# A state-space scan kernel: items reordered with channel groups innermost, a sixth readout on GpSimd, and the logarithm's correction moved to ScalarE and TensorE

## Chip, core and metric

One core of a Trainium2 chip runs the whole program. The metric is the device time of one launch in microseconds (us), from the first to the last instruction with what lies around them. Engines: TensorE (PE; its weight loads are PEld), VectorE (DVE), ScalarE (ACT), GpSimd (POOL), and SyncE (SP), whose queue issues most DMAs here.

## The reference

Two blocks on x of shape (4, 256, 24, 24). Each is a Mamba mixer and then a feed-forward layer with experts, each behind a normalisation and with a residual. The change lies in the mixer alone. A pixel shuffle by 2 makes 4 sequences of 2304 tokens and 64 channels, with one global token ahead of them.

```python
def mamba_block(seq, in_proj_w, conv_w, conv_b, x_proj_w, dt_proj_w, dt_proj_b, A_log, D, out_proj_w):
    u, z = jnp.split(jnp.einsum('bld,ed->ble', seq, in_proj_w), 2, axis=-1)
    up = jnp.pad(u, ((0, 0), (D_CONV - 1, 0), (0, 0)))
    u = jax.nn.silu(sum((up[:, k:k + L, :] * conv_w[:, k] for k in range(D_CONV))) + conv_b)
    dt, Bm, Cm = jnp.split(jnp.einsum('bld,ed->ble', u, x_proj_w), [DT_RANK, DT_RANK + D_STATE], axis=-1)
    dt = jax.nn.softplus(jnp.einsum('blr,dr->bld', dt, dt_proj_w) + dt_proj_b)
    A = -jnp.exp(A_log)
    def step(h, inputs):
        dt_t, B_t, C_t, u_t = inputs
        h = jnp.exp(dt_t[:, :, None] * A) * h + (dt_t * u_t)[:, :, None] * B_t[:, None, :]
        return (h, jnp.einsum('bdn,bn->bd', h, C_t))
    _, ys = jax.lax.scan(step, h0, xs)
    y = (ys.transpose(1, 0, 2) + u * D) * jax.nn.silu(z)
    return jnp.einsum('bld,ed->ble', y, out_proj_w)
```

There are 128 inner channels d and 16 states n. Everything is float32. The expert layers (top 2 of 8 with a shared expert; top 1 of 8 with a capacity) are not touched by the change.

## The kernel before

**Tiling.** `phase_mamba(l)` runs once for each block. A sequence is cut into 5 chunks of TC = 462 tokens, so there are NCH = 20 chunks a block. The 128 channels x 16 states of a chunk are 16 items of 128 partitions x 462 tokens: an item joins one of 4 channel groups (32 channels) with one of 4 state groups (4 states). Before, item i has channel group i // 4 and state group i % 4.

**An item's path.** ScalarE writes the decay exp(dt·A) into a PSUM bank (L630). GpSimd multiplies the rows dt·u and B to `dbu`, which has four buffers (L702). VectorE scans along the tokens (L813), in place in the bank, or, for an item in ON_POOL, from bank 4 into the SBUF buffer `last` (L810). The readout multiplies the states by the rows of C: on VectorE (L798, behind a copy of the last column as carry, L794) or, for items in ON_POOL, on GpSimd (L697). TensorE sums the products over states into `ysum` with a column selector (L512, L517), in the order SUM_ORDER. VectorE gates the finished chunk (L774) two items into the next one.

**Banks and slots.** Neighbouring items on VectorE form pairs. A pair is scanned as two instructions and read out as one, `read_out`, if its two state groups lie side by side (`at_once`). Pairs take PSUM banks 0-1 and 2-3 in turn, so the decays of a pair wait for the readout two pairs back (`hc_ready`). All items in ON_POOL share bank 4, and a decay there waits for the scan that used it last (`scan_done`). ScalarE issues in program order.

**Rows.** `rep` holds a chunk's rows of dt, dt·u, B and C, replicated over partitions, in two halves. SP stores the short rows to DRAM and loads them back replicated (`store_dt`, `replicate_dt`, `store_bc`, `replicate_bc`), 3.8 MB a chunk, in program order on one queue.

**Preparing a chunk.** While chunk k is scanned, chunk k + 2 is prepared on the side, at places written out by hand as item numbers (AT_...): u and z matmuls (`prep_u`, `prep_z`, one chunk sooner still), SiLU on ScalarE (`prep_silu`, behind item 3), the dt and B, C matmuls, then softplus as relu(v) + ln(1 + exp(-|v|)) + (e - ((1 + e) - 1)), e = exp(-|v|). The bracket at the end is the part of e that 1 + e rounds away. ScalarE does Abs, Relu and Exp (`prep_exp`, behind item 6), 1 + e (`prep_one`, 7), and the logarithm (`prep_ln`, 12); VectorE makes the remainder (`prep_rr`, L726, behind item 8); TensorE adds the three parts in PSUM (`prep_add`); ScalarE copies the sum out (`prep_dd`, 15), and GpSimd multiplies it by u (L660) at the end of the chunk. SiLU and the logarithm each need another activation table than the decays' Exp, so each is enclosed by two ACT_TABLE_LOADs.

## Time and profile before

| | |
|---|---|
| median of 3 runs | 1927.8 us (1924.62 to 1931.02) |
| the profiled execution | 1925.49 us, its span 1923.7 us |
| busy in the span | PE 1617.1, DVE 1250.0, POOL 1158.8, ACT 1012.7, PEld 995.0 us |
| DMA | 312.93 MB, mean 163 GB/s |
| mean granted TensorE clock | 0.926 |

The mean shares say little, since stages with different limits follow one another: a scan stage in each block (from about 73 to 572 us and from 1089 to 1588 us), and projections, routing and experts between and behind them. A row of a group of instructions gives the sum of their busy times and the mean of one; a row of the timeline gives the start, the time taken, and in brackets how long the engine was idle before it and what ended that.

### The profile page before, as it was taken

What the parts mean: (1) busy time and instruction counts of PE and PEld (TensorE: products, weight loads), DVE (VectorE), ACT (ScalarE), POOL (GpSimd) and SP (SyncE); (2) the same over time, 40 slices, a digit from 0 to 9 for tenths busy, and PEclk for the clock granted to TensorE, in tenths of its full rate; (3) what the DMA queues carried; (4) which work ended last, traced back from release to release, by engine and by line L of the source; (5) the groups of instructions that cost most, each with busy time, mean ns of one, the idle gap of its engine ahead of it and who ended that gap; (6) DMA issues with size and microseconds to landing.
All of it is one profiled execution on the core that took longest, in us unless ns stands there. A gap on an engine that the chain in (4) does not pass through costs nothing. (4 is left out here: it accounts for less than half of the span.)

```text
span 1923.7 us, 22854 instructions
## 1 busy us (share of the span) xinstructions
PE 1617.1 (84%) x6496; PEld 995.0 (52%) x6497; DVE 1250.0 (65%) x2100; ACT 1012.7 (53%) x1637; POOL 1158.8 (60%) x1141
## 2 busy tenths in 40 slices
PE   5788888888888998999982788888888888599996
PEld 3333333333338998889981233333333337566664
DVE  4799999999986531111115599999999996401012
ACT  4778777777762211222223777777777772122112
POOL 2599999999972001444435599999999982123310
PEclk8799999999995999999995799999999995599997
DMA  5788888888874205777765888888888882423313
GB/s 134 189 190 187 184 182 184 183 182 184 183 169 161 74 28 161 218 218 220 223 166 125 211 180 185 185 181 186 181 184 183 181 186 70 158 77 122 124 62 108
DMA packets 105572, 312.93 MB, mean 163 GB/s; under 512 B 19596, under 2 KB 75548, under 8 KB 94108
## 3 DMA queue, kind: packets, MB, share of 16 engines
q1 hardware_dynamic: 92936, 293.26, 62.6%
q0 software_dynamic: 12544, 18.63, 4.2%
q8 instruction: 35, 0.57, 0.1%
q14 instruction: 57, 0.47, 0.1%
HBM read 259.30 MB, written 52.51 MB: 162 GB/s over the span
## 5 line engine op out<-in xcount | busy, mean ns | idle before, releaser
L702 POOL TENSOR_TENSOR mamba_dbu<-mamba_rep 128x462 f32<-128x462 f32 x640 | 683.2, 1084 | 41.8 <-DVE mamba_state L813 30.9
L813 DVE TENSOR_TENSOR_SCAN mamba_state<-mamba_state,mamba_carry,mamba_dbu 128x462 f32<-128x462 f32 x440 | 504.8, 1172 | 0.7 <-ACT mamba_state L630 0.4
L630 ACT ACTIVATE mamba_state<-mamba_rep,all_m_acol 128x462 f32<-128x462 f32 x640 | 391.0, 638 | 208.4 <-DVE mamba_hc L798 196.2
L517 PE MATMUL mamba_ysum<-mamba_hc,all_sel 128*128 128x462 f32 x880 | 392.4, 565 | 55.1 <-DVE mamba_hc L798 54.1
L517 PEld LDWEIGHTS mamba_ysum<-mamba_hc,all_sel 128*128 128x128 f32 x880 | 159.9, 191 | 261.1 <-issue 133.5
L798 DVE TENSOR_TENSOR mamba_hc<-mamba_state,mamba_rep 128x924 f32<-128x924 f32 (+1 forms) x280 | 250.0, 905 | 0.0
L810 DVE TENSOR_TENSOR_SCAN mamba_last<-mamba_state,mamba_last,mamba_dbu 128x462 f32<-128x462 f32 x200 | 231.6, 1158 | 6.4 <-ACT mamba_state L630 6.3
L1433 DVE TENSOR_TENSOR moe_h<-moe_sg,moe_up 128x512 f32<-128x512 f32 x62 | 42.6, 688 | 285.3 <-PE moe_up L1242 278.8
L697 POOL TENSOR_TENSOR mamba_hcp<-mamba_last,mamba_rep 128x462 f32<-128x462 f32 x200 | 200.8, 1004 | 40.7 <-DVE mamba_last L810 39.2
L512 PE MATMUL mamba_ysum<-mamba_hcp,all_sel 128*128 128x462 f32 x400 | 187.7, 551 | 0.0
L1203 POOL DMA_INDIRECT token_rows<-moe_eo,moe_row x44 | 69.8, 1587 | 136.5 <-ACT moe_eo L1376 121.6
L1188 POOL DMA_INDIRECT moe_xs<-normed_rows,moe_row x44 | 43.5, 990 | 149.1 <-DVEq L1524 81.4
L1682 POOL DMA_INDIRECT last_rows<-experts_eo,all_row x32 | 31.5, 985 | 152.5 <-DVE experts_eo L1657 152.5
L1633 ACT ACTIVATE experts_hT<-experts_hid,weights_b 128x432 f32<-128x432 f32 x64 | 39.7, 621 | 155.9 <-PE experts_hid L1607 155.9
L1284 PE MATMUL moe_down<-weights_wd,moe_h 128*128 (+1 forms) x496 | 117.4, 380 | 0.8 <-ACT moe_eo L1376 0.8
L512 PEld LDWEIGHTS mamba_ysum<-mamba_hcp,all_sel 128*128 128x128 f32 x400 | 76.2, 190 | 80.0 <-issue 79.5
L453 PE MATMUL mamba_front<-mamba_u,all_m_wdt 128*128 128x462 f32 x88 | 49.1, 642 | 80.3 <-ACT mamba_sz L552 80.3
L1616 PE MATMUL experts_down<-weights_w,experts_hT 128*108 128x256 f32 x512 | 112.5, 380 | 1.3 <-ACT experts_hT L1633 0.7
L630 ACT ACT_TABLE_LOAD x80 | 102.6, 1283 | 1.4
L1616 PEld LDWEIGHTS experts_down<-weights_w,experts_hT 128*108 128x108 f32 x512 | 87.9, 173 | 24.5 <-ACT experts_hT L1633 1.9
L1607 PE MATMUL experts_hid<-experts_xT,weights_w 128*128 128x432 f32 x256 | 96.3, 535 | 1.1 <-issue 0.7
L1284 PEld LDWEIGHTS moe_down<-weights_wd,moe_h 128*128 128x128 f32 x496 | 89.5, 190 | 10.8 <-issue 1.2
(241 smaller groups left out, 2418.1 us busy)
## 6 DMA issues: line engine op xcount, KB each, us to landing
mamba_rep<-bc_rows SPq DMA_DIRECT2D x168, 462.0 KB, 14.3
mamba_rep<-dt_rows SPq DMA_DIRECT2D x168, 462.0 KB, 7.8
...
```

What stands on the lines that cost most here:

```text
L512: nc.tensor.matmul(ysum[:, 0:TC], sel[:, i // NM, :], hcp[:, n % HCP, :], start=False, stop=end).then_inc(hcp_summed, 1)
L517: nc.tensor.matmul(ysum[:, 0:TC], sel[:, i // NM, :], hc[:, HC_SLOT[n], :], start=False, stop=end).then_inc(hc_summed, 1)
L630: nc.scalar.activation(state[:, STATE_BANK[i], 0:TC], rep[:, par * REP_ROWS + i // NM, :], ACT.Exp, scale=m["acol"][:, i:i + 1]).then_inc( ...
L697: pool.tensor_tensor(hcp[:, n % HCP, :], last[:, n, :], rep[:, first + 3 * NG + i % NM, :], ALU.mult).then_inc(hcp_ready, 1)
L702: pool.tensor_tensor(dbu[:, i % 4, :], rep[:, first + NG + i // NM, :], rep[:, first + 2 * NG + i % NM, :], ALU.mult).then_inc(dbu_ready, 1)
L798: nc.vector.tensor_tensor(hc[:, HC_SLOT[n + w]:HC_SLOT[n + w] + at_once, :], state[:, bank + w:bank + w + at_once, 0:TC], rep[:, c_rows + ...
L810: nc.vector.tensor_tensor_scan(last[:, n, :], bank, dbu[:, i % 4, :], last[:, n, TC - 1:TC], ALU.mult, ALU.add).then_inc(scan_done, 1)
L813: nc.vector.tensor_tensor_scan(bank, bank, dbu[:, i % 4, :], carry[:, i:i + 1], ALU.mult, ALU.add).then_inc(scan_done, 1)
L1203: pool.indirect_dma_start(out=g["to"][r % 2][:, :], out_offset=bass.IndirectOffsetOnAxis(ap=row[:, r:r + 1], axis=0), in_=eo[:, r % 2, :], ...
L1284: mm = nc.tensor.matmul(down[:, 0:C], h[:, par, f * P:(f + 1) * P], weights, start=(f == 0), stop=(f == FC0 - 1), skip_group_check=True)
L1607: mm = nc.tensor.matmul(hid[:, f % 2, 0:CAP], w1[:, par, k, f * P:(f + 1) * P], xT[:, par, k, :], start=(k == 0), stop=(k == 1))
L1616: mm = nc.tensor.matmul(down[0:CT, i % 2, 0:C], hT[:, f, i * CT:(i + 1) * CT], w2[:, par, f, :], start=(f == 0), stop=(f == FC1 - 1))
```

## The change

Item i now has channel group i % 4 and state group i // 4, and A is laid out accordingly. ON_POOL becomes (0, 3, 6, 7, 10, 13): six items instead of five, with 6 and 7 next to each other; the ten items left on VectorE are five pairs. Each pair is read out by one instruction: its operand is one row of C, broadcast over the two items, or two rows for the pair 11-12. Banks and hc slots are counted on over chunk borders (`state_bank`, `bank_user`, `hc_slot`, `slot_user`); there are six hc slots instead of seven. The remainder is no longer made on VectorE: ScalarE writes 1 + e to `rr` and subtracts 1 from it (`prep_less`), and TensorE adds e and subtracts `rr` (four matmuls in `prep_add`). The preparation's places move: SiLU behind item 1 instead of 3, Exp 4 (6), 1 + e 5 (7), the subtraction and B, C 6 (8), the logarithm 9 (12), the copy 13 (15), TensorE's `prep_add` 5 (7). GpSimd's product dt·u comes behind the product of item 15, ahead of the last readout. SP's load of xs moves between the replication of dt and that of B and C.

```diff
-ON_POOL = (1, 4, 7, 10, 13)
+ON_POOL = (0, 3, 6, 7, 10, 13)
...
-STATE_BANK = tuple(4 if i in ON_POOL else GROUP[i] % 2 * 2 + SECOND[i] for i in range(ITEMS))
-STATE_GAP = tuple(min(n for n in range(1, ITEMS + 1) if STATE_BANK[i - n] == STATE_BANK[i]) for i in range(ITEMS))
+PAIR_SLOTS = 3
...
+HCP, HCD = 5, 2 * PAIR_SLOTS
+
+
+def state_bank(k, i):
+    return 4 if i in ON_POOL else (COPIES[-1] * k + GROUP[i]) % 2 * 2 + SECOND[i]
+
+
+def bank_user(k, i):
+    n = k * ITEMS + i - 1
+    while state_bank(*divmod(n, ITEMS)) != state_bank(k, i):
+        n -= 1
+    return divmod(n, ITEMS)
+
+
+def hc_slot(k, n):
+    i = ON_DVE[n]
+    return (COPIES[-1] * k + GROUP[i]) % PAIR_SLOTS * 2 + SECOND[i]
+
+
+def slot_user(k, n):
+    g = k * ND + n - 1
+    while hc_slot(*divmod(g, ND)) != hc_slot(k, n):
+        g -= 1
+    return g
...
-AT_SILU, AT_EXP, AT_ONE, AT_BC, AT_LN, AT_U, AT_DTU, AT_Y, AT_RR, AT_ADD, AT_DD = 3, 6, 7, 8, 12, 9, 1, 2, 8, 7, 15
+AT_SILU, AT_EXP, AT_ONE, AT_BC, AT_LN, AT_U, AT_DTU, AT_Y, AT_ADD, AT_DD = 1, 4, 5, 6, 9, 9, 15, 2, 5, 13
...
                 replicate_dt(k + 1)
+                sp.wait_ge(front_mm, START + MMS * (k + 2) + MM_Z)
+                load_xs(k + 3)
...
                 store_bc(k + 2)
                 store_dt(k + 2)
-                sp.wait_ge(front_mm, START + MMS * (k + 3) + MM_Z)
-                load_xs(k + 4)
...
-                        nc.tensor.matmul(ysum[:, 0:TC], sel[:, i // NM, :], hc[:, HC_SLOT[n], :],
+                        nc.tensor.matmul(ysum[:, 0:TC], sel[:, i % NG, :], hc[:, hc_slot(k, n), :],
...
                 pe.wait_ge(xs_loaded, 32 * (k + 1))
-                pe.wait_ge(front_dve, START + DVES * k)
+                if k > 0:
+                    pe.wait_ge(front_act, START + ACTS * (k - 1) + A_RELU)
...
                 pe.wait_ge(front_act, START + ACTS * k + A_LN)
-                nc.tensor.matmul(front[:, 1, 0:TC], g["ident"][:, :], ab[:, :], start=True, stop=False)
-                nc.tensor.matmul(front[:, 1, 0:TC], g["ident"][:, :], rx[:, :], start=False, stop=False)
-                pe.wait_ge(front_dve, START + DVES * k + D_R)
-                nc.tensor.matmul(front[:, 1, 0:TC], nident[:, :], rr[:, :], start=False, stop=True).then_inc(front_mm, 1)
+                nc.tensor.matmul(front[:, 1, 0:TC], g["ident"][:, :], ex[:, :], start=True, stop=False)
+                nc.tensor.matmul(front[:, 1, 0:TC], nident[:, :], rr[:, :], start=False, stop=False)
+                nc.tensor.matmul(front[:, 1, 0:TC], g["ident"][:, :], ab[:, :], start=False, stop=False)
+                nc.tensor.matmul(front[:, 1, 0:TC], g["ident"][:, :], rx[:, :], start=False, stop=True).then_inc(front_mm, 1)
...
                 act.wait_ge(front_mm, START + MMS * k + MM_DT)
-                act.wait_ge(front_dve, START + DVES * k)
+                if k > 0:
+                    act.wait_ge(front_mm, START + MMS * (k - 1) + MM_ADD)
...
-                nc.scalar.activation(front[:, 0, 0:TC], ex[:, :], ACT.Copy, bias=1.0).then_inc(front_act, 1)
+                nc.scalar.activation(rr[:, :], ex[:, :], ACT.Copy, bias=1.0).then_inc(front_act, 1)
+
+            def prep_less(k):
+                act.wait_ge(front_act, START + ACTS * k + A_ONE)
+                nc.scalar.activation(rr[:, :], rr[:, :], ACT.Copy, bias=-1.0).then_inc(front_act, 1)
...
-                        free = i - STATE_GAP[i]
-                        before = 0 if free >= 0 else 1
-                        free %= ITEMS
+                        chunk, free = bank_user(k, i)
                         if free in ON_POOL:
-                            act.wait_ge(scan_done, START + ITEMS * k + free + 1 - ITEMS * before)
+                            act.wait_ge(scan_done, START + ITEMS * chunk + free + 1)
                         else:
-                            act.wait_ge(hc_ready, START + ND * k + ON_DVE.index(LAST_OF[free]) + 1 - ND * before)
-                        nc.scalar.activation(state[:, STATE_BANK[i], 0:TC], rep[:, par * REP_ROWS + i // NM, :], ACT.Exp,
+                            act.wait_ge(hc_ready, START + ND * chunk + ON_DVE.index(LAST_OF[free]) + 1)
+                        nc.scalar.activation(state[:, state_bank(k, i), 0:TC], rep[:, par * REP_ROWS + i % NG, :], ACT.Exp,
                                              scale=m["acol"][:, i:i + 1]).then_inc(decay_ready, 1)
...
                         if i == AT_BC:
+                            prep_less(k + 2)
                             prep_bc(k + 2)
...
                         if i - 3 in ON_POOL:
                             read_out(i - 3)
+                        if i == AT_DTU:
+                            prep(k + 2)
                     for i in ON_POOL:
                         if i + 3 >= ITEMS:
                             read_out(i)
-                    prep(k + 2)
...
-            def prep_rr(k):
-                dve.wait_ge(front_act, START + ACTS * k + A_ONE)
-                nc.vector.scalar_tensor_tensor(out=rr[:, :], in0=front[:, 0, 0:TC], scalar=1.0, in1=ex[:, :],
-                                               op0=ALU.subtract, op1=ALU.subtract).then_inc(front_dve, 1)
...
-                        dve.wait_ge(hc_summed, START + ND * k + n + width - HC_GAP[n + width - 1])
-                        at_once = width if i % NM + width <= NM else 1
-                        for w in range(0, width, at_once):
-                            nc.vector.tensor_tensor(hc[:, HC_SLOT[n + w]:HC_SLOT[n + w] + at_once, :],
-                                                    state[:, bank + w:bank + w + at_once, 0:TC],
-                                                    rep[:, c_rows + (i + w) % NM:c_rows + (i + w) % NM + at_once, :], ALU.mult).then_inc(hc_ready, at_once)
+                        dve.wait_ge(hc_summed, START + max(slot_user(k, m) for m in range(n, n + width)) + 1)
+                        c_rep = rep[:, c_rows + i // NG:c_rows + (end - 1) // NG + 1, :]
+                        nc.vector.tensor_tensor(hc[:, slot:slot + width, :], state[:, bank:bank + width, 0:TC],
+                                                c_rep.broadcast_to([P, width, TC]), ALU.mult).then_inc(hc_ready, width)
```

## Rows read from the trace of the kernel before

**Rows 1.** Busy time by stretch, two stretches of the scan stage: length, then each engine.

```profile
98.12:545.25 447.13, 377.91 (x901) 159.26 (x900) 443.54 (x566) 347.80 (x522) 410.03 (x397) 0.99 0.84 184
1114.04:1561.16 447.12, 379.47 (x901) 159.88 (x900) 443.53 (x565) 347.79 (x522) 410.16 (x397) 0.98 0.85 184
```

**Rows 2.** Timeline of VectorE over one chunk: start, time taken, instruction, idle before.

```profile
346.52 1.18 DVE L813 TENSOR_TENSOR_SCAN mamba_state<-mamba_state,mamba_carry,mamba_dbu 128x462 f32<-128x462 f32 x1
...
350.90 1.18 DVE L813 TENSOR_TENSOR_SCAN mamba_state<-mamba_state,mamba_carry,mamba_dbu 128x462 f32<-128x462 f32 x1
352.26 1.18 DVE L810 TENSOR_TENSOR_SCAN mamba_last<-mamba_state,mamba_last,mamba_dbu 128x462 f32<-128x462 f32 x1 [0.18 <-ACT mamba_state L630]
353.36 0.14 DVE L794 COPY mamba_carry<-mamba_state 128x2 f32<-128x2 f32 x1
353.41 1.11 DVE L798 TENSOR_TENSOR mamba_hc<-mamba_state,mamba_rep 128x924 f32<-128x924 f32 x1
354.43 2.25 DVE L813 TENSOR_TENSOR_SCAN mamba_state<-mamba_state,mamba_carry,mamba_dbu 128x462 f32<-128x462 f32 x2
356.59 1.15 DVE L810 TENSOR_TENSOR_SCAN mamba_last<-mamba_state,mamba_last,mamba_dbu 128x462 f32<-128x462 f32 x1
357.66 0.13 DVE L794 COPY mamba_carry<-mamba_state 128x2 f32<-128x2 f32 x1
...
358.74 1.18 DVE L813 TENSOR_TENSOR_SCAN mamba_state<-mamba_state,mamba_carry,mamba_dbu 128x462 f32<-128x462 f32 x1
359.83 0.62 DVE L726 SCALAR_TENSOR_TENSOR mamba_rr<-mamba_front,mamba_ex 128x462 f32<-128x462 f32 x1
360.36 1.17 DVE L813 TENSOR_TENSOR_SCAN mamba_state<-mamba_state,mamba_carry,mamba_dbu 128x462 f32<-128x462 f32 x1
...
366.88 1.17 DVE L798 TENSOR_TENSOR mamba_hc<-mamba_state,mamba_rep 128x462 f32<-128x462 f32 x2
367.97 2.24 DVE L813 TENSOR_TENSOR_SCAN mamba_state<-mamba_state,mamba_carry,mamba_dbu 128x462 f32<-128x462 f32 x2
...
371.36 1.18 DVE L813 TENSOR_TENSOR_SCAN mamba_state<-mamba_state,mamba_carry,mamba_dbu 128x462 f32<-128x462 f32 x1
```

**Rows 3.** Timeline of ScalarE over the same chunk.

```profile
347.88 1.28 ACT L551 ACT_TABLE_LOAD   x1
...
351.58 1.79 ACT L630 ACTIVATE mamba_state<-mamba_rep,all_m_acol 128x462 f32<-128x462 f32 x3
353.31 0.63 ACT L558 ACTIVATE mamba_ab<-mamba_front,all_m_vec 128x462 f32<-128x462 f32 x1
...
356.90 0.62 ACT L630 ACTIVATE mamba_state<-mamba_rep,all_m_acol 128x462 f32<-128x462 f32 x1
357.78 0.65 ACT L630 ACTIVATE mamba_state<-mamba_rep,all_m_acol 128x462 f32<-128x462 f32 x1 [0.26 <-DVE mamba_last L810]
358.86 1.22 ACT L630 ACTIVATE mamba_state<-mamba_rep,all_m_acol 128x462 f32<-128x462 f32 x2 [0.43 <-DVE mamba_hc L798]
360.09 1.28 ACT L569 ACT_TABLE_LOAD   x1
...
363.29 1.79 ACT L630 ACTIVATE mamba_state<-mamba_rep,all_m_acol 128x462 f32<-128x462 f32 x3
```

**Rows 4.** The logarithm's line: durations in ns (min/median/max), first and last start.

```profile
L569 ACT ACT_TABLE_LOAD  x44: 1283/1283/1283, 37.3 to 1574.7; - x44
```

**Rows 5.** Timeline of GpSimd, the start and the end of the same chunk.

```profile
344.24 5.16 POOL L702 TENSOR_TENSOR mamba_dbu<-mamba_rep 128x462 f32<-128x462 f32 x5
349.36 1.00 POOL L697 TENSOR_TENSOR mamba_hcp<-mamba_last,mamba_rep 128x462 f32<-128x462 f32 x1
...
366.98 1.00 POOL L697 TENSOR_TENSOR mamba_hcp<-mamba_last,mamba_rep 128x462 f32<-128x462 f32 x1 [0.97 <-DVE mamba_last L810]
```

**Rows 6.** Waits from 98 to 568 us: us in total, times, longest.

```profile
POOL mamba_dbu L702 <- DMA mamba_rep<-bc_rows: 1.0, 2, 0.8
```

**Rows 7.** Timeline of SP's queue: the load of xs.

```profile
371.52 1.24 SPq L322 DMA_DIRECT2D mamba_xs<-seq_scratch  x2
```

More of the change, by code:

```diff
@@ L50 @@
 GROUP = tuple(COPIES[i] - 1 for i in range(ITEMS))
-STATE_BANK = tuple(4 if i in ON_POOL else GROUP[i] % 2 * 2 + SECOND[i] for i in range(ITEMS))
-STATE_GAP = tuple(min(n for n in range(1, ITEMS + 1) if STATE_BANK[i - n] == STATE_BANK[i]) for i in range(ITEMS))
+PAIR_SLOTS = 3
 LAST_OF = tuple(i + 1 if FIRST[i] else i for i in range(ITEMS))
 SUM_ORDER = tuple(sorted(range(ITEMS), key=lambda i: LAST_OF[i] + 2 if i in ON_DVE else i + 3.1))
-HCP = 5
-HC_SLOT = (0, 1, 2, 3, 4, 5, 6, 1, 2, 3, 4)
-HC_GAP = tuple(min(d for d in range(1, ND + 1) if HC_SLOT[n - d] == HC_SLOT[n]) for n in range(ND))
-HCD = max(HC_SLOT) + 1
-AT_SILU, AT_EXP, AT_ONE, AT_BC, AT_LN, AT_U, AT_DTU, AT_Y, AT_RR, AT_ADD, AT_DD = 3, 6, 7, 8, 12, 9, 1, 2, 8, 7, 15
+HCP, HCD = 5, 2 * PAIR_SLOTS
[15 more added lines that the diff above has]
+AT_SILU, AT_EXP, AT_ONE, AT_BC, AT_LN, AT_U, AT_DTU, AT_Y, AT_ADD, AT_DD = 1, 4, 5, 6, 9, 9, 15, 2, 5, 13
 START = 16
@@ L420, in _ @@
             sp.wait_ge(bc_stored, 16 * (NCH + 2))
-            sp.wait_ge(xs_loaded, 32 * (NCH + 4))
+            sp.wait_ge(xs_loaded, 32 * (NCH + 3))
             sp.wait_ge(dt_stored, 16 * NG * (NCH + 2))
@@ L511, in _ @@
                         pe.wait_ge(hcp_ready, START + NP_ * k + n + 1)
-                        nc.tensor.matmul(ysum[:, 0:TC], sel[:, i // NM, :], hcp[:, n % HCP, :],
+                        nc.tensor.matmul(ysum[:, 0:TC], sel[:, i % NG, :], hcp[:, (NP_ * k + n) % HCP, :],
                                          start=False, stop=end).then_inc(hcp_summed, 1)
@@ L523, in _ @@
                         prep_z(k + 3)
-            pe.wait_ge(front_dve, START + DVES * (NCH + 2))
+            pe.wait_ge(front_act, START + ACTS * (NCH + 2))
             for t in range(NT):
@@ L585, in prep_rest @@
                 prep_one(k)
+                prep_less(k)
                 prep_bc(k)
@@ L696, in read_out @@
                         pool.wait_ge(hcp_summed, START + NP_ * k + n + 1 - HCP)
-                        pool.tensor_tensor(hcp[:, n % HCP, :], last[:, n, :], rep[:, first + 3 * NG + i % NM, :],
+                        pool.tensor_tensor(hcp[:, (NP_ * k + n) % HCP, :], last[:, n, :], rep[:, first + 3 * NG + i // NG, :],
                                            ALU.mult).then_inc(hcp_ready, 1)
@@ L701, in _ @@
                         pool.wait_ge(scan_done, START + ITEMS * k + i - 3)
-                        pool.tensor_tensor(dbu[:, i % 4, :], rep[:, first + NG + i // NM, :], rep[:, first + 2 * NG + i % NM, :],
+                        pool.tensor_tensor(dbu[:, i % 4, :], rep[:, first + NG + i % NG, :], rep[:, first + 2 * NG + i // NG, :],
                                            ALU.mult).then_inc(dbu_ready, 1)
@@ L719, in _ @@
         def _(dve):
-            for s in (scan_done, carry_done, hc_ready, front_dve, added):
+            for s in (scan_done, carry_done, hc_ready, added):
                 dve.sem_inc(s, START)
             dve.sem_inc(y_ready, START - 1)
-            def prep_rr(k):
-                dve.wait_ge(front_act, START + ACTS * k + A_ONE)
-                nc.vector.scalar_tensor_tensor(out=rr[:, :], in0=front[:, 0, 0:TC], scalar=1.0, in1=ex[:, :],
-                                               op0=ALU.subtract, op1=ALU.subtract).then_inc(front_dve, 1)
             def statistics(t):
@@ L761, in _ @@
             normalise(NT // GT - 1)
-            prep_rr(1)
             if l == 0:
@@ L791, in read_out @@
                         end = LAST_OF[i] + 1
[L792 removed]
+                        n, width, bank, slot = ON_DVE.index(i), end - i, state_bank(k, i), hc_slot(k, ON_DVE.index(i))
                         dve.wait_ge(scan_done, START + ITEMS * k + end)
                         nc.vector.tensor_copy(carry[:, i:end], state[:, bank:bank + width, TC - 1]).then_inc(carry_done, 1)
[L795 to L800 removed]
+                        dve.wait_ge(hc_summed, START + max(slot_user(k, m) for m in range(n, n + width)) + 1)
+                        c_rep = rep[:, c_rows + i // NG:c_rows + (end - 1) // NG + 1, :]
+                        nc.vector.tensor_tensor(hc[:, slot:slot + width, :], state[:, bank:bank + width, 0:TC],
+                                                c_rep.broadcast_to([P, width, TC]), ALU.mult).then_inc(hc_ready, width)
                     for i in range(ITEMS):
@@ L805, in _ @@
                         dve.wait_ge(dbu_ready, done + 1)
-                        bank = state[:, STATE_BANK[i], 0:TC]
+                        bank = state[:, state_bank(k, i), 0:TC]
                         if i in ON_POOL:
@@ L1776, in layout @@
         out[f"L{l}_cwT"] = c("conv_w").T
-        out[f"L{l}_alog"] = c("A_log").reshape(NG, DG, NM, NS).transpose(3, 1, 0, 2).reshape(P, ITEMS)
+        out[f"L{l}_alog"] = c("A_log").reshape(NG, DG, NM, NS).transpose(3, 1, 2, 0).reshape(P, ITEMS)
         out[f"L{l}_xpw"] = c("x_proj_w")
```

14 lines of the change are left out of this document (3 added, 11 removed).

## The prediction

> **What bounds the kernel now.** First the busy time by stretch, to see which stage holds the time. Two stretches of the scan stage, one in each block, hold 18 chunks each: GpSimd's 397 instructions are 22 a chunk. 447.13 us over 18 is 24.84 us a chunk, the same in both, and VectorE is busy for 443.5 of the 447 [rows 1]. The 40 chunks take 994 us of the span of 1923.7. The rest (set-up, projections, experts, output) is hardly touched, so the question is what one chunk costs.
>
> Then VectorE's timeline over one chunk [rows 2]. An item is a number, T is the start of a chunk's first scan, and steps go from start to start, because VectorE's instructions overlap a little. The chunk runs from 346.52 to 371.36, again 24.84. The reader is to see that the only wait is 0.18 us for a decay of ScalarE; all else is VectorE's own work. Next ScalarE's timeline of the same chunk [rows 3]: it waits for VectorE to free PSUM banks, and is held up by two blocks of its own, SiLU (347.88 to 351.58, 3.70 us) and the logarithm (360.09 to 363.29, 3.20 us). Both are mostly table loads of 1.283 us [rows 4]. Last GpSimd, the DMA waits, SP's queue [rows 5 to 7], and TensorE's share: GpSimd is busy 410.03/18 = 22.8 us a chunk, TensorE 377.91/18 = 21.0 [rows 1]; GpSimd waits 0.97 us for a scan before its last readout, and twice in 18 chunks, 1.0 us in all, for replicated B and C rows.
>
> **What VectorE saves.** Before, the 11 items on VectorE are one single and five pairs, and one pair, 11-12, crosses a state group and is read out as two singles: four double and three single readouts a chunk, and six carry copies. After, items 1-2, 4-5, 8-9, 11-12 and 14-15 are five pairs, and the new operand (one row broadcast, or two rows) lets each be read out at once. Steps from [rows 2]:
> - the logarithm's remainder leaves VectorE: 359.83 to 360.36, -0.53;
> - three single readouts go: 366.88 to 367.97 is 1.09 for two, so -1.64; one double comes: 353.41 to 354.43, +1.02;
> - one carry copy goes: 353.36 to 353.41, -0.05;
> - one scan in place becomes one into GpSimd's buffer: 354.43 to 356.59 is 1.08 each, the other kind, 356.59 to 357.66, is 1.07: nothing;
> - the wait before item 4: 350.90 to 352.26 is 1.36 where 1.09 is usual; the SiLU block that causes it moves to item 1: -0.27, if nothing waits there (below).
>
> 24.84 - 0.53 - 1.64 + 1.02 - 0.05 - 0.27 = 23.37 us. Left alone, VectorE would be 1.47 us a chunk, 59 us in all, faster. A broadcast row is not in the trace of before; a double with two rows is, and is nearest: 1.02. From above it is bounded by two singles, 1.09: 0.07 on four readouts, 0.3 us a chunk. Less than 1.02 is excluded, since the elements are as many.
>
> **Where ScalarE takes it back.** All of GpSimd's items share one PSUM bank (4). With 6 and 7 both on GpSimd, the decay of 7 can't be written before the scan of 6 has ended. ScalarE works in order, so the decays of 8 and 9, then the logarithm block, now behind item 9, and then the decay of 10 queue behind that wait; VectorE's scan of 10 waits for the last. Before, the block stood behind item 12, and the next two decays that VectorE needed, 11 and 12, were written ahead of it: 358.86 to 360.08, while VectorE was at item 8 (358.74).
>
> From the end of scan 6, on ScalarE [rows 3]: 0.04 to start (a scan ends at 356.59 + 1.15 = 357.74 [rows 2], the decay starts at 357.78); three decays 1.80 (two take 358.86 to 360.09 = 1.23, a third 1.79 - 1.22 = 0.57 more); the block 3.20; the decay of 10 and its hand-over 0.68 (the first decay behind the SiLU block starts at 351.58, the scan that it releases at 352.26). Sum 5.72. On VectorE from the same moment [rows 2]: its next instruction starts 0.08 before that end (357.66), then 0.05 copy, 1.02 readout of 4-5, 1.07 scan 7, 2.16 scans 8 and 9: 4.22. So scan 10 waits 1.50 us in every chunk. 23.37 + 1.50 = 24.87 against 24.84: the saving is spent where it arises, and 40 x 0.03 = +1 us is left. Some 30 steps rounded to 0.01 leave ±0.1 a chunk, ±4 us.
>
> The row of table loads shows 1.283 us each [rows 4], and the block has room for two of them and a logarithm of about 0.6, no more [rows 3]. The Trainium skill (ScalarE: Activation LUTs, What ACT_TABLE_LOAD costs) gives about 1283 ns for the load and about 1380 ns for a drain with each switch of set. On the load trace and page agree; the drain is not to be seen here. By the page the wait before scan 10 would come to an estimated 4.3 us, not 1.50.
>
> **The other edits, at nothing, and what covers them.**
> - ScalarE's subtraction, some 0.57 as a decay: what follows the three decays behind the SiLU block, 3.59 (353.31 to 356.90), becomes 4.16 and ends at T + 7.0; the decay of 7 can't start before T + 9.3 (six scans at 1.08, the gate as long as the remainder, 0.53, copy and readout 1.07, scan 6 to its end 1.15, and 0.04). Without that cover: 0.57.
> - SiLU behind item 1: the decay of 1 is freed by the readout of 11-12, 3.30 us before T (1.02 + 3.39 from 367.97 to 371.36, less 1.11). It starts at T - 3.26, the block at T - 2.6, the decay of 2 is ready at T + 1.8 and wanted at T + 2.16. Cover 0.36.
> - TensorE's fourth matmul of the sum, and its wait for the logarithm after six sums: a matmul is at most 21.0/25 = 0.84 [rows 1], so 21.8 of 24.9. The logarithm ends at T + 13.0 (decays from 9.3, 1.80, and 3.20 less a load), the four matmuls at 16.4, sums 6 to 9 at 19.8, u and z of the next chunk at 22.3; SiLU wants them at T + 23.5 (1.3 before the next T). Cover 1.2.
> - The waits on VectorE's remainder now name ScalarE's Relu and TensorE's sum of the chunk before, both done half a chunk earlier.
> - GpSimd's sixth readout, 1.00 [rows 5]: 22.8 + 1.0 = 23.8 at most, and 23.4 by steps (17 products at 5.12/5, six readouts at 1.00). Under 24.87, with products up to four items ahead. Without ScalarE's wait this would be the next bound.
> - DMA: the product dt·u comes ahead of the last readout and of the wait in front of it, so SP's chain (store, replicate dt, replicate B and C) starts 1.97 sooner [rows 5]; the load of xs moves between the two replications, 1.24 [rows 7]. Net 0.7 sooner, where before GpSimd waited 1.0 in 18 chunks [rows 6]; and VectorE's first scan comes 2.3 behind GpSimd's first product (344.24 [rows 5], 346.52).
> - Item order, six hc slots for seven, the column selector by item: as many instructions and bytes as before; a pair's slots are wanted three pairs later, its sums follow within one.
>
> **Sum.** Profiled execution 1925.49, span 1923.7; plus 1 is 1926.5. The runs lie from 1924.6 to 1931.0, their median 1927.8, 2.3 over the profiled one: forecast 1928.
>
> **The rivals.**
> 1. Faster: scan 10 doesn't wait. The logarithm block would have to fall where ScalarE idles, or decays run further ahead than one bank lets them. Then a chunk is 23.4 (VectorE) to 23.8 (GpSimd), 42 to 59 us less in 40: about 1878. For it: the removed work is real. Against it: the order in the code. Chance 0.14; a wait of half the size, about 1900, 0.07.
> 2. Slower: TensorE falls behind, SiLU starts late and scan 2 waits. Place: z of the next chunk, cover 1.2 + 0.36. It decides from 1.6 us of delay, and each further us is 40 in all; 2.3 us of delay make 1956. For it: the row of TensorE's busy time, and the new wait in its order. Against it: the granted clock of 0.98 to 0.99 in this stage [rows 1]. Chance 0.16, the dearer broadcast (+12, 1940) counted in.
> 3. Slower still: each switch costs an emptied engine besides the load. Priced as one more load each, 1.28, two in the block, the wait before scan 10 grows by 2.57 and the time by 103, to 2031. Against it [rows 3, 4]. Chance 0.01. The drain on the skill's page, above, would be such a cost.
> 4. The forecast, 0.62: work saved, wait of the same size, own range 1922 to 1934.
>
> **Range and chances.** About 0.3% (5.8 us) is what a measurement of this kernel can tell from no change. Faster 0.21, same 0.62, slower 0.17. The range goes from 1896, which leaves out rival 1 but for the half wait, to 1942, which leaves out the later part of rival 2.
>
> **What would show it.** In the profile after: no remainder on VectorE; five doubles a chunk; VectorE waiting about 1.5 us before the scan of item 10, for a decay, and hardly elsewhere, so busy some 23.4 of 24.87; ScalarE idle about 2.3 us before the decay of 7, released by the scan of 6; the block still 3.2. I am wrong if a chunk takes under 24.7, or if waits show before item 2 or on replicated rows.

## The result and the profile after

| | before | after |
|---|---|---|
| median, 4 runs each | 1926.21 us (1922.5 to 1931.02) | 1939.85 us (1937.4 to 1940.37) |
| ratio | 1 | 1.0067, 95% interval 1.005 to 1.0083 |
| profiled execution, its span | 1925.49, 1923.7 | 1939.93, 1938.2 |

The changed kernel is 0.7% slower. The time lies inside the predicted range, near its upper end, on the side that had a chance of 0.17, and outside the forecast's own range of 1922 to 1934. That it is in the range at all is luck: the room above 1934 was kept for TensorE falling behind and for a dearer broadcast row, and neither came. The mechanism that the prediction put its weight on is there, with a wait of 1.41 us where 1.50 was forecast; the slowdown comes from elsewhere.

The busy time by stretch of the changed kernel, 18 chunks in each block (length, then PE, PEld, DVE, ACT, POOL busy with their instructions, granted clock, DMA share, GB/s; to be read against [rows 1]):

```profile
104.70:552.26 447.56, 389.08 (x937) 165.89 (x936) 421.51 (x494) 357.64 (x541) 436.84 (x415) 1.00 0.85 184
1128.34:1575.89 447.55, 389.08 (x937) 165.87 (x936) 421.51 (x494) 357.62 (x541) 436.91 (x415) 1.00 0.85 184
```

A chunk takes 447.56/18 = 24.86 us, where it took 24.84 [rows 1]. VectorE has lost 22 us of work in each stretch and the stretch has become no shorter. The timeline of VectorE over one chunk, answering to [rows 2] (item 0, items 6 to 10, and item 0 of the next chunk):

```profile
353.41 1.17 DVE L823 TENSOR_TENSOR_SCAN mamba_last<-mamba_state,mamba_last,mamba_dbu 128x462 f32<-128x462 f32 x1
...
361.49 1.15 DVE L823 TENSOR_TENSOR_SCAN mamba_last<-mamba_state,mamba_last,mamba_dbu 128x462 f32<-128x462 f32 x1
362.56 0.13 DVE L809 COPY mamba_carry<-mamba_state 128x2 f32<-128x2 f32 x1
362.61 1.11 DVE L812 TENSOR_TENSOR mamba_hc<-mamba_state,mamba_rep 128x924 f32<-128x924 f32 x1
363.64 1.17 DVE L823 TENSOR_TENSOR_SCAN mamba_last<-mamba_state,mamba_last,mamba_dbu 128x462 f32<-128x462 f32 x1
364.73 2.23 DVE L826 TENSOR_TENSOR_SCAN mamba_state<-mamba_state,mamba_carry,mamba_dbu 128x462 f32<-128x462 f32 x2
368.36 1.18 DVE L823 TENSOR_TENSOR_SCAN mamba_last<-mamba_state,mamba_last,mamba_dbu 128x462 f32<-128x462 f32 x1 [1.41 <-ACT mamba_state L651]
...
378.24 1.17 DVE L823 TENSOR_TENSOR_SCAN mamba_last<-mamba_state,mamba_last,mamba_dbu 128x462 f32<-128x462 f32 x1
```

The row at 361.49 is the scan of item 6, the one at 368.36 the scan of item 10, idle for 1.41 us before it. The timeline of ScalarE over the same time, answering to [rows 3]:

```profile
359.86 0.53 ACT L603 ACTIVATE mamba_bc<-mamba_front 32x462 f32<-32x462 f32 x1
362.68 1.79 ACT L651 ACTIVATE mamba_state<-mamba_rep,all_m_acol 128x462 f32<-128x462 f32 x3 [2.29 <-DVE mamba_last L823]
364.48 1.28 ACT L591 ACT_TABLE_LOAD   x1
365.78 0.59 ACT L591 ACTIVATE mamba_ab<-mamba_ex 128x462 f32<-128x462 f32 x1
366.38 1.28 ACT L651 ACT_TABLE_LOAD   x1
367.68 2.55 ACT L651 ACTIVATE mamba_state<-mamba_rep,all_m_acol 128x462 f32<-128x462 f32 x4
```

ScalarE sits idle for 2.29 us until the scan of 6 ends, writes the decays of 7, 8 and 9, and only then turns to the logarithm, 364.48 to 367.68 = 3.20 us, with the decay of 10 behind it. The waits from 98 to 568 us (in all, times, longest) say that it is so in every chunk, 26.7/19 = 1.41, and that replicated rows are not to blame [rows 6]:

```profile
DVE mamba_last L823 <- ACT mamba_state L651: 26.7, 19, 1.4
...
POOL mamba_dbu L724 <- DMA mamba_rep<-bc_rows: 0.8, 1, 0.8
```

So 18 chunks give +0.43 us, and 40 would give about +1. Where the rest of the spans' 14.53 us is, is read from starts on VectorE's timeline: a block's first statistics (7.25 before, 7.08 after; block 2 1025.59, 1035.57), its first scan (73.11, 77.21; 1089.49, 1101.14), and the scan that begins its second and its twentieth chunk, which bound the stretches above and in [rows 1].

| stretch | before | after | difference |
|---|---|---|---|
| start to first statistics, block 1 | 7.25 | 7.08 | -0.17 |
| set-up of block 1, first statistics to first scan | 65.86 | 70.13 | +4.27 |
| first chunk | 25.01 | 27.49 | +2.48 |
| 18 chunks | 447.13 | 447.56 | +0.43 |
| twentieth chunk, projections, experts, to block 2's statistics | 480.34 | 483.31 | +2.97 |
| set-up of block 2 | 63.90 | 65.57 | +1.67 |
| first chunk | 24.55 | 27.20 | +2.65 |
| 18 chunks | 447.12 | 447.55 | +0.43 |
| twentieth chunk to the end | 362.51 | 362.31 | -0.20 |

**The set-up.** Ahead of the first scan, chunks 0 and 1 are prepared with no scan beside them, so an instruction more in the preparation's chain is not covered. TensorE's timeline of the last sum there, first before, then after, each with ScalarE's instruction that waits for it (the copy of the sum, behind which the first decays come):

```profile
63.96 1.91 PE L458 MATMUL mamba_front<-mamba_ab,all_ident 128*128 128x462 f32 x2
65.66 1.75 PE L459 MATMUL mamba_front<-mamba_rx,all_ident 128*128 128x462 f32 x2
67.20 1.46 PE L461 MATMUL mamba_front<-mamba_rr,mamba_nident 128*128 128x462 f32 x2
68.70 0.56 ACT L575 ACTIVATE mamba_dd<-mamba_front 128x462 f32<-128x462 f32 x1 [4.62 <-PE mamba_front L461]
```

```profile
66.59 1.91 PE L475 MATMUL mamba_front<-mamba_ex,all_ident 128*128 128x462 f32 x2
68.29 1.75 PE L476 MATMUL mamba_front<-mamba_rr,mamba_nident 128*128 128x462 f32 x2
69.83 1.75 PE L477 MATMUL mamba_front<-mamba_ab,all_ident 128*128 128x462 f32 x2
71.37 1.40 PE L478 MATMUL mamba_front<-mamba_rx,all_ident 128*128 128x462 f32 x2
72.81 0.56 ACT L597 ACTIVATE mamba_dd<-mamba_front 128x462 f32<-128x462 f32 x1 [6.09 <-PE mamba_front L478]
```

TensorE's busy times by stretch (its second figure is the busy time, the third from the end the granted clock), before and after:

```profile
63.96:68.50 4.54, 4.54 (x8) 2.18 (x7) 0.00 (x0) 0.12 (x1) 0.00 (x0) 0.53 0.78 264
```

```profile
66.59:72.61 6.02, 6.02 (x9) 2.80 (x9) 0.00 (x0) 0.13 (x1) 0.00 (x0) 0.53 0.31 87
```

The granted clock is 0.53 in both, near the lower of TensorE's two levels, 1.2 GHz; just ahead stand two short matmuls of 4x128. From start to start one matmul (two instructions, x2) takes 69.83 - 68.29 = 1.54 us, nearly twice the 0.84 that the prediction took from the scan stage. There are four of them in each preparation instead of three, and the subtraction on ScalarE (0.5) is one more link of the same chain. ScalarE idles for 6.09 us on this sum where it was 4.62.

**The first chunk.** VectorE's timeline, items 0 to 2:

```profile
77.21 1.18 DVE L823 TENSOR_TENSOR_SCAN mamba_last<-mamba_state,mamba_last,mamba_dbu 128x462 f32<-128x462 f32 x1 [0.39 <-DVE mamba_last L798]
78.31 1.16 DVE L826 TENSOR_TENSOR_SCAN mamba_state<-mamba_state,mamba_carry,mamba_dbu 128x462 f32<-128x462 f32 x1
81.99 1.19 DVE L826 TENSOR_TENSOR_SCAN mamba_state<-mamba_state,mamba_carry,mamba_dbu 128x462 f32<-128x462 f32 x1 [2.52 <-ACT mamba_state L651]
```

and ScalarE's:

```profile
76.38 1.22 ACT L651 ACTIVATE mamba_state<-mamba_rep,all_m_acol 128x462 f32<-128x462 f32 x2
77.61 1.28 ACT L568 ACT_TABLE_LOAD   x1
...
80.01 1.28 ACT L651 ACT_TABLE_LOAD   x1
81.31 1.78 ACT L651 ACTIVATE mamba_state<-mamba_rep,all_m_acol 128x462 f32<-128x462 f32 x3
```

In a steady chunk the decays of 0 and 1 are written while VectorE still reads out the chunk before. The first chunk has none before it: ScalarE writes two decays, enters the SiLU block behind item 1, and VectorE waits 2.52 us for the third (2.24 in block 2). Before, the block stood behind item 3, and ScalarE wrote four decays ahead of it:

```profile
72.26 2.36 ACT L630 ACTIVATE mamba_state<-mamba_rep,all_m_acol 128x462 f32<-128x462 f32 x4
```

**GpSimd.** It is busy for 436.84/18 = 24.27 us a chunk. The sixth readout and the others take 1.113 us on average (a group's row of the page: busy time and mean in ns, then idle time), where the prediction took 1.00:

```profile
L719 POOL TENSOR_TENSOR mamba_hcp<-mamba_last,mamba_rep 128x462 f32<-128x462 f32 x240 | 267.2, 1113 | 21.8 <-DVE mamba_last L823 19.8
```

### The profile page after: what moved, and what is told of

Read it like the earlier page. It is cut to its first block and busy times, and to the rows that moved or that the text cites. A ratio compares the mean times of both kernels' runs of the same rounds, so it can differ in the third digit from the quotient of the medians.

```text
span 1938.2 us, 23020 instructions
## 1 busy us (share of the span) xinstructions
PE 1648.8 (85%) x6584; PEld 1013.2 (52%) x6585; DVE 1198.9 (62%) x1936; ACT 1036.7 (53%) x1681; POOL 1219.0 (63%) x1181
## 5 line engine op out<-in xcount | busy, mean ns | idle before, releaser
L826 DVE TENSOR_TENSOR_SCAN mamba_state<-mamba_state,mamba_carry,mamba_dbu 128x462 f32<-128x462 f32 x400 | 448.5, 1166 | 4.8 <-ACT mamba_state L651 4.8
L534 PE MATMUL mamba_ysum<-mamba_hc,all_sel 128*128 128x462 f32 x800 | 355.3, 566 | 82.8 <-DVE mamba_hc L812 80.3
L823 DVE TENSOR_TENSOR_SCAN mamba_last<-mamba_state,mamba_last,mamba_dbu 128x462 f32<-128x462 f32 x240 | 279.7, 1165 | 58.8 <-ACT mamba_state L651 56.2
L534 PEld LDWEIGHTS mamba_ysum<-mamba_hc,all_sel 128*128 128x128 f32 x800 | 142.7, 190 | 282.5 <-DVE mamba_hc L812 179.5
L719 POOL TENSOR_TENSOR mamba_hcp<-mamba_last,mamba_rep 128x462 f32<-128x462 f32 x240 | 267.2, 1113 | 21.8 <-DVE mamba_last L823 19.8
L812 DVE TENSOR_TENSOR mamba_hc<-mamba_state,mamba_rep 128x924 f32<-128x924 f32 x200 | 222.3, 1111 | 0.0
L529 PE MATMUL mamba_ysum<-mamba_hcp,all_sel 128*128 128x462 f32 x480 | 219.3, 552 | 0.0
L529 PEld LDWEIGHTS mamba_ysum<-mamba_hcp,all_sel 128*128 128x128 f32 x480 | 91.5, 191 | 96.1 <-issue 96.1
L1387 ACT ACTIVATE moe_eo<-moe_down,moe_weight 128x256 f32<-128x256 f32 x44 | 20.8, 473 | 136.3 <-PE moe_down L1295 136.3
```

The costliest lines, as they stand in the source:

```text
L529: nc.tensor.matmul(ysum[:, 0:TC], sel[:, i % NG, :], hcp[:, (NP_ * k + n) % HCP, :], start=False, stop=end).then_inc(hcp_summed, 1)
L534: nc.tensor.matmul(ysum[:, 0:TC], sel[:, i % NG, :], hc[:, hc_slot(k, n), :], start=False, stop=end).then_inc(hc_summed, 1)
L719: pool.tensor_tensor(hcp[:, (NP_ * k + n) % HCP, :], last[:, n, :], rep[:, first + 3 * NG + i // NG, :], ALU.mult).then_inc(hcp_ready, 1)
L812: nc.vector.tensor_tensor(hc[:, slot:slot + width, :], state[:, bank:bank + width, 0:TC], c_rep.broadcast_to([P, width, TC]), ALU.mult).th ...
L823: nc.vector.tensor_tensor_scan(last[:, n, :], bank, dbu[:, i % 4, :], last[:, n, TC - 1:TC], ALU.mult, ALU.add).then_inc(scan_done, 1)
L826: nc.vector.tensor_tensor_scan(bank, bank, dbu[:, i % 4, :], carry[:, i:i + 1], ALU.mult, ALU.add).then_inc(scan_done, 1)
```

## The experiments

The theory: a steady chunk is held by ScalarE's queue, where the logarithm stands between a wait for bank 4 and a decay that VectorE needs soon; the slowdown is made in set-ups and first chunks. Its rivals: GpSimd with six readouts, at 24.27 busy of 24.86, sets the pace (then the wait for ScalarE is only where its lateness shows); or TensorE does.

| run | median us | ratio to before, 95% interval | chunk us |
|---|---|---|---|
| changed kernel | 1939.85 | 1.0067 (1.005 to 1.0083) | 24.86 |
| e1_ln10 | 1920.43 | 0.9962 (0.995 to 0.9975) | 24.32 to 24.36 |
| e2_short | 1939.13 | 1.007 (1.0054 to 1.0087) | 24.86 |
| e3_corr_only | 1911.76 | 0.9928 (0.9911 to 0.9944) | 24.28 to 24.30 |
| e4_silu_first | 1936.09 | 1.006 (1.0042 to 1.0077) | 24.86 |
| e5_setup | 1928.35 | 1.0004 (0.9992 to 1.0016) | 24.86 |
| e8_ln10_short | 1893.81, one run | | 23.83 to 23.86 |
| e10_bank7 | 1950.25 | 1.0126 (1.0097 to 1.0155) | 25.27 |
| e12_ln10_rows | 1918.94 | 0.9959 (0.9947 to 0.9971) | 24.32 |
| e14_split | 1903.58 | 0.9872 (0.9857 to 0.9887) | 24.03 |

**The logarithm behind item 10 instead of 9.** One number of the changed kernel:

```diff
-AT_SILU, AT_EXP, AT_ONE, AT_BC, AT_LN, ... = 1, 4, 5, 6, 9, ...
+AT_SILU, AT_EXP, AT_ONE, AT_BC, AT_LN, ... = 1, 4, 5, 6, 10, ...
```

> The changed kernel with one number moved: the logarithm behind item 10 instead of 9, so that the decay of 10 is written ahead of the two table loads. Theory A (scan 10 waits because its decay queues behind the logarithm block, which queues behind bank 4's wait for scan 6): the wait of 1.4 us before scan 10 goes, some 0.3 us appears before scan 11, and a chunk falls from 24.84 to 23.7, or to about 24.4 if GpSimd, whose work in the changed kernel's trace adds up to some 24.4 us a chunk, is next. Time 18 to 45 us below the changed kernel, about 1918. Theory B (GpSimd's sixth readout or the replicated rows already set the chunk): 24.84 stays, 1940.

The wait before scan 10 is gone, and 0.54 to 0.50 us a chunk with it. Not 1.41: VectorE now waits 0.29 for the decay of 11, and later 0.38 for TensorE before the gate, as its timeline shows, and its own instructions take 0.19 more a chunk (busy for 424.85 us in 18 chunks, where it was 421.51):

```profile
363.11 2.26 DVE L826 TENSOR_TENSOR_SCAN mamba_state<-mamba_state,mamba_carry,mamba_dbu 128x462 f32<-128x462 f32 x2 [0.29 <-ACT mamba_state L651]
...
374.64 0.64 DVE L789 TENSOR_TENSOR mamba_y<-mamba_ysum,mamba_sz 128x462 f32<-128x462 f32 x1 [0.38 <-PE mamba_ysum L534]
```

**GpSimd's readouts and their sums cut to 16 of 462 columns**, in the changed kernel:

```diff
-nc.tensor.matmul(ysum[:, 0:TC], sel[:, i % NG, :], hcp[:, (NP_ * k + n) % HCP, :],
+nc.tensor.matmul(ysum[:, 0:16], sel[:, i % NG, :], hcp[:, (NP_ * k + n) % HCP, 0:16],
...
-pool.tensor_tensor(hcp[:, (NP_ * k + n) % HCP, :], last[:, n, :], rep[:, first + 3 * NG + i // NG, :],
+pool.tensor_tensor(hcp[:, (NP_ * k + n) % HCP, 0:16], last[:, n, 0:16], rep[:, first + 3 * NG + i // NG, 0:16],
```

> The changed kernel with GpSimd's six readouts and TensorE's sums of them over 16 of 462 columns; this leaves out most of those items' contribution to y. It takes some 6 us a chunk off GpSimd and 4 us off TensorE. Theory A (ScalarE's queue sets the chunk): 24.84 stays, the time within 4 us of 1940. Theory B (GpSimd, TensorE or the rows behind them set it): a chunk falls towards VectorE's 23.4, 40 to 58 us less, 1882 to 1900.

The chunk stays at 24.86 though GpSimd and TensorE have less to do, and the waits before scan 10 are the same 25.3 us in 18 chunks: neither engine sets the chunk's length. ScalarE's queue does.

**The correction alone.** The kernel before with only the remainder's move to ScalarE and TensorE (`prep_less`, the four matmuls of `prep_add`, no `prep_rr`); items, places and readouts as before.

> The kernel before with the correction alone moved to ScalarE and TensorE; item order, five readouts on GpSimd and all places as before. Theory A: a chunk loses VectorE's 0.53 us (24.3), 21 us in all; the set-up of each block gains some 4 us, since the extra matmul and the extra ScalarE pass stand twice in its serial chain: net about 13 below the kernel before, 1913, first scan at about 77 us. Theory C (the later start comes from the item order or from the moved load of xs): first scan stays at 73.1 us, 1905.

It came out at 1911.76, and at 1912.65 a second time (e3_again, 0.9926). A chunk is 24.30, 0.54 less than before: the remainder's 0.53, all of it gained, since the decays behind the logarithm are still written ahead of it (VectorE waits 2.6 us for ScalarE in 18 chunks). This part alone is worth 0.7%; the other edits of the change cost twice that. The run also separates the two costs above. Its set-ups are 67.85 and 66.11 us, 70.10 and 65.42 the second time, about as long as the changed kernel's, with items and the load of xs as before: the correction alone lengthens the set-up. Its first chunks are 24.45 to 24.67, where they were 25.01 and 24.55: the first chunk's part comes from the other edits.

**No correction in chunks 0 and 1.** Matmuls of e and of the remainder, and the subtraction, only from chunk 2 on:

```diff
+if k >= 2:
+    nc.tensor.matmul(front[:, 1, 0:TC], g["ident"][:, :], ex[:, :], start=True, stop=False)
+    nc.tensor.matmul(front[:, 1, 0:TC], nident[:, :], rr[:, :], start=False, stop=False)
+nc.tensor.matmul(front[:, 1, 0:TC], g["ident"][:, :], ab[:, :], start=k < 2, stop=False)
...
-prep_less(k)
```

> The changed kernel without the correction in chunks 0 and 1 alone, which are prepared in the set-up (no subtraction, two matmuls in place of four; this leaves out a rounding term of those chunks). Theory A: each of the two preparations loses two matmuls of about 1.55 us at the set-up's lower clock and 0.5 us on ScalarE, so the first scan comes 5 to 7 us sooner than 77.2 us, likewise in the second block: 10 to 14 us less, about 1928. The chunks from 1 on stay at 24.84. Theory C: no change, 1940.

The set-ups fall to 63.58 and 63.34 us (70.13 and 65.57), 8.8 together, the first chunks to 25.95 and 24.84 (27.49 and 27.20), 3.9, and the median by 11.5: four matmuls and two subtractions a block, of 88 and 22, are worth that much. The first chunks gain because ScalarE gets a lead: in block 1 it has two decays written at 69.67, 1.15 us ahead of the first scan, and the wait before item 2 falls to 1.00. The kernel before has a remainder and its matmul there too, which this run does without, so it bounds the change's term from above: the difference to before, +5.9 in the table, is the term.

**SiLU behind item 3 in the first chunk.**

```diff
-if i == AT_SILU:
+if i == (AT_SILU if k > 0 else 3):
```

> The changed kernel with SiLU behind item 3 instead of 1 in the first chunk of each block alone. Theory A (the first chunk is 2.5 us longer because no decay can be written ahead there, so that scan 2 waits behind the SiLU block): the first chunks fall from 27.5 and 27.2 to about 25.0, all others stay at 24.86, 5 us less in all, about 1935. If the long first chunk comes from the rows or GpSimd instead, it stays.

The first chunks became 26.34, not 25.0. The wait of 2.52 before item 2 is gone; two smaller ones stand before items 4 and 5, whose decays now queue behind the block, and more than half of the gain is lost. The medians of the two kernels differ by 3.8 us, which their intervals don't separate; the reading rests on the rows below. VectorE's timeline:

```profile
81.18 1.19 DVE L826 TENSOR_TENSOR_SCAN mamba_state<-mamba_state,mamba_carry,mamba_dbu 128x462 f32<-128x462 f32 x1 [0.25 <-ACT mamba_state L651]
...
83.41 1.19 DVE L826 TENSOR_TENSOR_SCAN mamba_state<-mamba_state,mamba_carry,mamba_dbu 128x462 f32<-128x462 f32 x1 [1.05 <-ACT mamba_state L651]
```

**A buffer of its own for the decay of 7.** In SBUF, so that it need not wait for bank 4:

```diff
+own7 = sb("own7", [P, TC])
...
-bank = state[:, state_bank(k, i), 0:TC]
+bank = own7[:, :] if i == 7 else state[:, state_bank(k, i), 0:TC]
```

> The changed kernel with the decay of item 7 in an SBUF buffer of its own; places as in the changed kernel, the logarithm behind item 9. Theory A (bank 4, shared by 6 and 7, holds up ScalarE's queue): ScalarE no longer waits for the scan of 6 before 7, the wait before scan 10 goes, and a chunk falls from 24.86 to 24.0 to 24.4, where GpSimd's own work (24.2 in the changed kernel) is next: about 1917. Theory A' (the logarithm's place alone matters, the bank doesn't): 1.4 us before scan 10 stay, 1940.

It missed by 33 us. What it was to show, it does: ScalarE writes this decay without waiting for scan 6, and no wait is left before scan 10. But the scan of 7, whose two inputs now both lie in SBUF, takes 2.6 times as long (duration in ns: min/median/max, first and last start):

```profile
L824 DVE TENSOR_TENSOR_SCAN mamba_last<-mamba_state,mamba_last,mamba_dbu x200: 1143/1152/1180, 75.5 to 1605.5; 128x462 f32<-128x462 f32 x100
L824 DVE TENSOR_TENSOR_SCAN mamba_last<-mamba_own,mamba_last,mamba_dbu x40: 1166/3010/3964, 88.4 to 1596.0; 128x462 f32<-128x462 f32 x40
```

The scan itself is no slower from SBUF: the shortest of the 40, 1166, is as fast as the others. What holds it up shows in the timelines of VectorE and GpSimd, first one of the long scans, then one of the two short ones:

```profile
364.82 3.15 DVE L824 TENSOR_TENSOR_SCAN mamba_last<-mamba_own,mamba_last,mamba_dbu 128x462 f32<-128x462 f32 x1
365.81 1.19 POOL L725 TENSOR_TENSOR mamba_dbu<-mamba_rep 128x462 f32<-128x462 f32 x1
...
88.40 1.17 DVE L824 TENSOR_TENSOR_SCAN mamba_last<-mamba_own,mamba_last,mamba_dbu 128x462 f32<-128x462 f32 x1
88.44 2.08 POOL L725 TENSOR_TENSOR mamba_dbu<-mamba_rep 128x462 f32<-128x462 f32 x1
```

The long scan ends 0.97 us behind the end of GpSimd's last product beside it (367.97 and 367.00), and so do all 38 that take long, within 0.01. The two short scans start just ahead of GpSimd's product, and then it is the product that takes 2.08 us; no other of the 640 exceeds 1.22. So in this run each of the two engines waited until the other's instructions had ended. The Trainium skill (SBUF — State Buffer, Who interferes with whom) states that a VectorE instruction with two SBUF inputs contends with a GpSimd instruction that reads SBUF; the 3.01 us in the median, and the 2.08, agree with that. The chunk's account closes: 1.86 more for this scan, less the wait of 1.41, is 0.45, and the chunk grew by 0.41.

**Short readouts and the logarithm behind 10, together.**

> The kernel with the logarithm behind item 10, and GpSimd's six readouts and TensorE's sums of them over 16 of 462 columns; this leaves out most of those items' contribution to y. If GpSimd and TensorE set that kernel's chunk of 24.32: it falls to VectorE's 23.4 plus 0.3 for decay 11, 23.7. If not (replicated rows), 24.3 stays.

Alone each gave 0 and 0.5 us a chunk, together 1.0: behind ScalarE's wait there is a next bound, and it lies in the readouts or their sums. In this run GpSimd itself waits for rows (26.1 us in 16 times, where it was 0.8 in one), but VectorE doesn't wait for GpSimd: of the 430 us from 110 to 540 it works 422.11 and waits 7.0 for decays.

**Which of the two it is.** GpSimd's readouts are long or short in two discrete lengths, 1.16 or 1.00, by a pattern: long where the two rows of 462 that it multiplies have row numbers of the same parity. Before, no readout had such rows; the change gave them to four of the six. Other row numbers for `last`, in the kernel of e1, make all of them short:

```diff
+LAST_ROW = (1, 3, 0, 2, 5, 4)
...
-last[:, n, :]
+last[:, LAST_ROW[n], :]
```

> The kernel with the logarithm behind item 10, and the six rows of GpSimd's scan buffer in another order (1, 3, 0, 2, 5, 4), so that each readout takes one operand from an odd and one from an even row. In the traces so far a GpSimd product takes 1.16 us where both rows have the same parity and 1.00 where they differ, without an exception. If that is the cause: all readouts 1.00, GpSimd loses 4 x 0.16 = 0.64 us a chunk, and as it is next to fully busy there (0.20 us idle a chunk), a chunk falls from 24.32 to about 24.0, set by VectorE with its waits for decay 11 and for the gate; 8 to 13 us less, about 1909. If the parity is chance: four of six readouts stay at 1.16 and 24.32 stays.

The pattern is right. The readouts of the kernel before, of the changed kernel, and of this one (duration in ns: min/median/max):

```profile
L697 POOL TENSOR_TENSOR mamba_hcp<-mamba_last,mamba_rep x200: 991/1003/1026, 75.4 to 1581.6; 128x462 f32<-128x462 f32 x100
```

```profile
L719 POOL TENSOR_TENSOR mamba_hcp<-mamba_last,mamba_rep x240: 992/1163/1192, 78.6 to 1596.4; 128x462 f32<-128x462 f32 x120
```

```profile
L720 POOL TENSOR_TENSOR mamba_hcp<-mamba_last,mamba_rep x240: 992/1006/1031, 78.4 to 1577.9; 128x462 f32<-128x462 f32 x120
```

But the chunk stays at 24.32 where 24.0 was expected: a shorter GpSimd is worth nothing here, so it isn't the next bound. TensorE's and VectorE's timelines of this kernel show what is:

```profile
361.26 1.04 PE L476 MATMUL mamba_front<-mamba_ex,all_ident 128*128 128x462 f32 x2 [1.85 <-ACT mamba_ab L592]
```

```profile
374.75 0.64 DVE L790 TENSOR_TENSOR mamba_y<-mamba_ysum,mamba_sz 128x462 f32<-128x462 f32 x1 [0.38 <-PE mamba_ysum L535]
```

TensorE idles for 1.85 us on the logarithm before the first of the four matmuls, has no gap from there to the end of the chunk's sums, and VectorE's gate waits 0.38 for those. Three of the four matmuls don't need the logarithm.

**The logarithm's matmul last, behind a wait of its own.** On top of e12 (the logarithm behind item 10, the row order); SiLU of the first chunk behind item 3.

```diff
-pe.wait_ge(front_act, START + ACTS * k + A_LN)
+pe.wait_ge(front_act, START + ACTS * k + A_BC)
 nc.tensor.matmul(front[:, 1, 0:TC], g["ident"][:, :], ex[:, :], start=True, stop=False)
 nc.tensor.matmul(front[:, 1, 0:TC], nident[:, :], rr[:, :], start=False, stop=False)
-nc.tensor.matmul(front[:, 1, 0:TC], g["ident"][:, :], ab[:, :], start=False, stop=False)
-nc.tensor.matmul(front[:, 1, 0:TC], g["ident"][:, :], rx[:, :], start=False, stop=True).then_inc(front_mm, 1)
+nc.tensor.matmul(front[:, 1, 0:TC], g["ident"][:, :], rx[:, :], start=False, stop=False)
+pe.wait_ge(front_act, START + ACTS * k + A_LN)
+nc.tensor.matmul(front[:, 1, 0:TC], g["ident"][:, :], ab[:, :], start=False, stop=True).then_inc(front_mm, 1)
```

> Four edits on the changed kernel together: the logarithm behind item 10, the six rows in the other order, SiLU behind item 3 in the first chunk alone, and the sum of the three terms split, so that TensorE adds e, the rounded e and the Relu before it waits for the logarithm and only the last matmul behind it. In the two kernels with the logarithm behind item 10 TensorE runs without a gap from the end of that wait to the gate, which waits 0.38 us for it. Theory: TensorE's queue behind the logarithm sets their chunk of 24.32; with three of four matmuls ahead of the wait it ends 2.3 us sooner, the gate no longer waits, and a chunk is VectorE's 23.4 plus 0.3 before scan 11, 23.7, or up to 24.0 if the replicated rows hold GpSimd up. First chunks about 25. Time about 1899, 1892 to 1908. If GpSimd or the rows set the 24.32, the chunk stays and only the first chunks gain, 1914.

1903.58 us, a chunk of 24.03: 1.3% faster than before, 1.9% than the changed kernel, and below the correction alone, 1912.65 (e3_again) on the same chip. The waits from 96 to 566 us show what is left to VectorE: small ones for a decay behind the logarithm, and for GpSimd's products, which now wait for replicated rows.

```profile
POOL mamba_dbu L726 <- DMA mamba_rep<-bc_rows: 11.1, 13, 1.4
...
DVE mamba_state L828 <- ACT mamba_state L653: 4.4, 15, 0.3
DVE mamba_last L825 <- POOL mamba_dbu L726: 4.2, 7, 1.1
```

## Why the prediction was right and wrong

1. **VectorE's work, 23.37 us.** Right: 24.86 - 1.41 is 23.45, and it is busy for 421.51/18 = 23.42. The broadcast readout costs what a double with two rows did, 1.03 (362.61 to 363.64) against 1.02, so the dearer broadcast fell away.
2. **The wait before scan 10, 1.50.** Right: 1.41 in each chunk, with ScalarE idle for 2.29 (forecast 2.3) and a block of 3.20. Run e1 shows that the place of the logarithm is its cause, and e2 that neither GpSimd nor TensorE holds the chunk.
3. **The chunk, 24.87, and +1 us in 40.** Right: 24.86. No drain beside the table loads: the load's 1.28 and the logarithm's 0.59 follow each other at 1.30 and 0.60 from start to start, which rules out rival 3.
4. **The covers.** They held in the steady chunk: the subtraction ends before 360, and the decay of 7 starts at 362.68; item 2 doesn't wait; rows arrive. GpSimd's readout was taken too short, 1.00 from [rows 5] against 1.113: that price held for rows of differing parity, which the change took from four of the six. So the 23.8 that was to be the most became 24.27, still under 24.86, and this cost nothing. (The 1.0 us of [rows 6] is that of 19 chunks, not 18; nothing hangs on it.)
5. **The step that failed: "The rest (set-up, projections, experts, output) is hardly touched."** Costs were hidden behind the steady chunk's work, and the 2 set-ups and 2 first chunks have no such work. The terms missing from the sum are set-up +5.9 and first chunk +5.1 in the profiled executions (table above). The set-up's size scatters between executions: a second one of each kernel has 64.92 and 64.28 before, 68.76 and 67.22 after, +6.8 together, and with the runs whose set-up is the same as the changed kernel's (e1, e2, e4, e8, e10, e12) the two lie from 133.0 to 138.1 together, where they were 129.2 and 129.8: +3.3 to +8.9. The prediction had the pieces: a matmul's price, the subtraction's 0.57, a SiLU block that fits because the decay of 1 starts at T - 3.26, a lead that a first chunk doesn't have. e3 shows that the correction alone makes the set-up longer and the first chunk not; e5 takes the correction away where nothing covers it and gives back 11.5; e4 shows that the SiLU block's place is the cause in the first chunk, by the 2.52 that disappears, and that the order behind it must move too.
6. **Rival 1's price was too high.** Without the wait it put a chunk at 23.4 to 23.8. Without it e1 has 24.32: TensorE's sums, late behind the logarithm, were the next bound, though the prediction gave TensorE a cover of 1.2 (with the logarithm an item earlier). It reckoned that cover to the next SiLU, and not to the gate, which comes two items into the next chunk and waits for the same queue. e14 bears this out: beside an edit of the first chunk alone, it differs from e12 only in TensorE's order, and a chunk goes from 24.32 to 24.03.

**What stays open.** The stretch from the twentieth chunk to the next block's statistics grew by 2.97, and by 3.12 in the second executions (480.75 before, 483.87 after); it is a fifth of the slowdown. No instruction of the change lies in the experts that fill it. Part of it is TensorE's wait there for rows gathered by DMA: 13.4 and 12.5 us before, 15.0 and 15.7 after. The stretch and this wait move in other runs too: e3 has 480.81 (wait 11.3) and, the same kernel again, 482.13 (14.1), e10 has 482.51 (12.8) and e12 486.92 (17.2), though their experts are the same. Whether the change makes the rows come later, or this is scatter, no run here separates.
